# Where the leading score maxima stand in the projection's last group

### Which function is being tuned?

```python
# x: [2, 2048, 1024] float32, 32 query heads and 8 key/value heads of 32
x = x + _layernorm(attn(_layernorm(x)))      # attn: qkv projection, rope, block-sparse causal softmax, dense
x = x + _layernorm(ffn(_layernorm(x)))       # ffn: base product plus routed LoRA experts

# in attn
qkv = jnp.einsum('bsh,oh->bso', hidden_states, w_qkv) + b_qkv
q, k = _rope(q, cos, sin), _rope(k, cos, sin)
scores = jnp.einsum('bqhd,bkhd->bhqk', q, k) * SM_SCALE
scores = jnp.where(mask[None, None], scores, jnp.finfo(scores.dtype).min)
probs = jax.nn.softmax(scores, axis=-1)
ctx = jnp.einsum('bhqk,bkhd->bqhd', probs, v)
```

### What does the change do?

The first leading item goes from behind block 2 of row 2 to behind its block 7, five blocks on. Row 2 has one item for three; rows 7 and 8 have three for two (now behind blocks 2, 5 and 7); row 9 keeps two. TensorE's order of items and their number are the same. VectorE's row 8 takes two items for four: the two that stand behind the value blocks of row 9 come behind all rows, with the four already there.

```diff
-        LEAD_AT = {(r, k): 1 for r in range(2, 7) for k in (2, 5, 7)}
-        LEAD_AT |= {(r, k): 1 for r in range(7, QK_TILES) for k in (3, 7)}
+        LEAD_AT = {(2, 7): 1}
+        LEAD_AT |= {(r, k): 1 for r in range(3, QK_TILES - 1) for k in (2, 5, 7)}
+        LEAD_AT |= {(QK_TILES - 1, k): 1 for k in (3, 7)}
         LEAD_AFTER_V = {3: 1, 6: 1, 9: 1}
         LEAD_REDUCED = {r - 1: sum(LEAD_AT.get((r, k), 0) for k in range(KC))
-                        + LEAD_AFTER_V.get(r, 0) * sum(v == r for v in V_AT) for r in range(2, QK_TILES)}
+                        + LEAD_AFTER_V.get(r, 0) * (r < QK_TILES - 1 and sum(v == r for v in V_AT))
+                        for r in range(2, QK_TILES)}
         ROW_AT = 7
```

### Where does the old version spend its time?

How to read it: one execution, slowest core, us unless ns; L and a number is a source line. 1 busy time by engine, 2 the same in 40 slices (tenths; PEclk the granted TensorE clock), 3 DMA queues, 4 the chain that set the end, 5 groups by cost and what they waited for, 6 DMA issues and landing times. The chain is left out here.

```text
span 3153.5 us, 50817 instructions
## 1 busy us (share of the span) xinstructions
PE 3056.8 (97%) x18656; PEld 2161.3 (69%) x18656; DVE 2022.7 (64%) x4894; ACT 1329.7 (42%) x2535; POOL 1700.7 (54%) x1043
## 2 busy tenths in 40 slices
PE   6999999899999999999999999999789999999997
PEld 5888888655555555555555555555479999999996
DVE  7766775576666766666666666666155555555554
ACT  3222222256666666666666666666411111111111
POOL 2222222268878888888878888888612222222221
PEclk9999999899999999999999999999899999999998
DMA  5333333313212232123222232121252222222221
GB/s 181 124 114 122 122 130 108 110 36 84 66 46 70 69 80 64 38 70 83 59 64 58 70 83 59 40 71 52 70 201 79 80 80 80 80 80 80 80 79 37
DMA packets 214040, 259.92 MB, mean 82 GB/s; under 512 B 48160, under 2 KB 131616, under 8 KB 213792
## 3 DMA queue, kind: packets, MB, share of 16 engines
q1 hardware_dynamic: 213792, 256.68, 28.3%
HBM read 165.85 MB, written 90.24 MB: 81 GB/s over the span
## 5 line engine op out<-in xcount | busy, mean ns | idle before, releaser
L1214 ACT ACTIVATE probs<-ps_s 128x512 f32<-128x512 f32 (+2 forms) x1856 | 945.1, 577 | 500.8 <-PE ps_s L1280 474.6
L1154 POOL TENSOR_TENSOR total<-total,probs 128x2048 f32<-128x2048 f32 (+6 forms) x288 | 810.5, 2814 | 27.0 <-POOL total L1154 2.8
L1280 PE MATMUL ps_s<-qp,kp 97*128 97x512 f32 (+3 forms) x2368 | 757.1, 364 | 7.2 <-ACT probs L1214 3.2
L1280 PEld LDWEIGHTS ps_s<-qp,kp 97*128 97x128 f32 x2368 | 425.5, 190 | 283.4 <-ACT probs L1214 146.9
L233 DVE CUSTOM_DVE_ANT_0 masked<-ps_d,mask_diag 128x512 bf16<-128x512 f32 (+3 forms) x667 | 421.9, 638 | 171.9 <-PE ps_d L142 171.1
L1300 PE MATMUL ps_o<-probs,v_a 128*32 128x512 f32 (+7 forms) x4736 | 473.1, 491 | 11.9 <-POOL probs L1127 5.9
L142 PE MATMUL ps_d<-kp,qp 96*128 96x512 f32 (+3 forms) x1178 | 461.5, 395 | 1.8
L237 DVE TENSOR_REDUCE part_max<-ps_d 128x1 f32<-128x512 f32 (+2 forms) x511 | 318.6, 624 | 155.3 <-PE ps_d L142 152.9
L1508 POOL TENSOR_TENSOR rstd<-var_eps,minus_half_f 128x1 f32<-128x1 f32 x96 | 52.9, 551 | 551.4 <-DVE var_eps L1580 551.4
L493 POOL TENSOR_TENSOR swapped<-swapped,cos_sin 128x512 f32<-128x512 f32 x80 | 126.1, 1576 | 360.4 <-DVE swapped L597 360.4
L1140 POOL TENSOR_TENSOR total<-probs 128x1536 f32<-128x1536 f32 (+1 forms) x64 | 275.4, 4303 | 22.6 <-ACT probs L1214 13.5
(11 more groups left out here) (144 smaller groups left out, 5223.5 us busy)
## 6 DMA issues: line engine op xcount, KB each, us to landing
qp<-q_hi SPq DMA_DIRECT2D x128, 256.0 KB, 3.9
xin<-x_dram SPq DMA_DIRECT2D x32, 512.0 KB, 4.0
q_hi<-hi SPq DMA_DIRECT2D x64, 256.0 KB, 2.0
q_lo<-lo SPq DMA_DIRECT2D x64, 256.0 KB, 2.3
qp<-q_lo SPq DMA_DIRECT2D x64, 256.0 KB, 4.6
o_all<-o_sb SPq DMA_DIRECT2D x64, 256.0 KB, 2.5
ctx_t<-o_all SPq DMA_DIRECT2D x32, 512.0 KB, 6.4
inv<-inv_sums SPq DMA_DIRECT2D x128, 128.0 KB, 5.9
```

The costliest lines, as they stand in the source:

```text
L1154: pool.tensor_tensor(into, into, probs[gs % 4][:, :, at:at + end - start], ALU.add).then_inc(added, 1)
L1214: act.activation(probs[gs % 4][:, h, cols], ps_s[tile % 3][:, cols], ACT.Exp).then_inc(exp_done, 1)
L1280: mm = pe.matmul(ps_s[tile % 3][:, at:at + end - start], kp[w // UPB % 2][0:3 * HD + 1, key * P:(key + 1) * P], qp[w % 4][0:3 * HD + 1, h, ...
```

### What were the times without the change?

| | |
|---|---|
| median of 3 runs | 3155.32 us (3153.68 to 3155.43) |
| profiled execution | 3155.3 us, span 3153.5 us |
| TensorE busy | 3056.8 us (97%) |
| VectorE busy | 2022.7 us (64%) |
| ScalarE busy | 1329.7 us (42%) |
| GpSimd busy | 1700.7 us (54%) |
| first and last leading score matmul | 548.6 and 616.2 us into the span |
| first score matmul of `attend` | 618.62 us |

### What was predicted before the run?

TensorE was taken to bound the last group through its rows and VectorE the projection's end. Gains of 2.3 us (load wait) and 3.5 us (tail, net) sum to 5.8 us, giving 3149.4 us, range 3147.3 to 3151.9.

### Faster or slower?

New time over old: 0.9977, so close to no change.

| | before | after |
|---|---|---|
| median of 20 runs | 3155.48 us | 3148.73 us |
| ratio, with 95% interval | | 0.9977 (0.9968 to 0.9986) |
| profiled execution | 3155.3 us, span 3153.5 us | 3148.1 us, span 3146.3 us |
| swap of row 1 to the first score matmul of `attend` | 545.31 to 618.62: 73.31 us | 544.69 to 611.51: 66.82 us |
| first score matmul to the last eight products with the totals (they sum the softmax's rows) | 1639.53 us | 1639.50 us |

The kernel is faster by 6.75 us by the medians; by the ratio it is 7.3 us, with an interval of 4.4 to 10.1. One of the 20 executions of the kernel before took 3720.44 us; it is a slow one, and the ratio leaves it out. The swap of row 1 is VectorE's last work ahead of the first place that the diff touches. Counted from it, the attention stage begins 6.49 us earlier, and the two stretches behind it are as long as before within 0.1 us.

The account below looks back on a forecast made before the run.

Parts of the forecast that it names:

- Step 1: At the first leading chunk of the last group, TensorE's wait for the queries' load goes: 2.3 us gained, VectorE follows.
- Step 2: VectorE, without waits of 1.30 and 2.86 us, starts row 9 some 5.1 us earlier; 7.2 us to leftover reductions either way.
- Step 3: At the projection's end, six reductions take about 4.2 us for 2.6: 1.6 us back, 3.5 us net.
- Step 4: VectorE bounds the projection's end, scores starting about 0.9 us after its last reduction; the last stores should not limit.
- Step 5: Stages behind the projection merely shift by the sum of 5.8 us, giving 3149.4 us.
- The feared way to the slower side: ScalarE's delay before row 7 reaches the stores, disturbing attention's waits: some 12 us lost, about 3162 us; slower 0.04.
- Same within 0.2%: Whole kernel's time stays within 0.2% of before, bound at 3149.0 us; chance 0.51, against 0.45 for faster.

### Why was the prediction right, and where it was off?

**The main cause.** The kernel became 6.75 us faster (ratio 0.9977, 0.9968 to 0.9986), because two separate waits in the last projection group went. In the traces of before and after, the attention stage begins 6.49 us earlier, counted from VectorE's swap of row 1 in that group. Of this, 2.40 us are TensorE's wait for the queries' load, and 4.09 us lie behind row 9: VectorE's wait for chunks behind the last value blocks. Without it VectorE takes up row 9 5.16 us sooner; 1.46 us go back to two more reductions at the end, and 0.44 us come on top because the last value store no longer ends the projection. Each part made alone gave its share: the changed places alone 2.41 us, VectorE's changed order alone 4.09 us from the last chunk of row 9 on. The sum is 6.50, so the parts add up at the start of the stage. By the totals they gained 0.9 and 3.6 us for 6.75 together; each of these gains is known only within about 3 us, so the totals neither confirm the sum nor speak against it.

**Step 1, TensorE gains 2.3 us and VectorE follows.** Right: 2.40 us measured.

**Step 2, row 9 starts 5.1 us earlier on VectorE, and 7.2 us from there to the leftovers.** Right. Counted from the reduction of row 9's last chunk, the swap of row 9 came after 6.72 us before (601.19 to 607.91) and after 1.56 us now (598.17 to 599.73), 5.16 us sooner. The stretch behind it takes 7.24 us for 7.19.

**Step 3, six reductions take 4.2 us for 2.6.** Right in kind and nearly in size: 4.06 us for 2.60, so 1.46 us given back for 1.6 forecast.

**Step 4, VectorE bounds the end of the projection.** This step failed for the kernel before. The next stage began 2.71 us after the issue of the last value store, both there and with the changed places alone. A product of 0.42 us put behind VectorE's last reduction left the stretch from the last chunk of row 9 to the first scores at 17.85 us for 17.86; in the changed kernel the same product moved the stage by 0.32 us. So the end passed from the store to VectorE, which gave 0.44 us more than a sum over VectorE's times. The forecast asked only whether the stores would limit the new kernel, and not whether they limited the old one. With 0.1 us each from steps 1 and 3, this makes up the difference between the forecast 5.8 and the 6.5 us at the stage's start.

The last two value stores, of 128 KB each and issued by SyncE's queue, took 2.2 us from issue to landing in the median. The Trainium skill, in the page "DMA: Bandwidth & Descriptors", section "Anatomy of one DMA — SWDGE (gpsimd) path", puts a fixed cost of about 2.0 us on each DMA that GpSimd issues, most of it the receipt from the target memory. The traces are near that figure, on SyncE's queue too.

**Step 5, the later stages merely shift.** Right for the two profiled executions: the attention stage took 1639.50 us for 1639.53, and what follows it 895.29 for 895.35. With VectorE's order alone the stage took 1640.24 us. As a rule it is too simple. With the changed places alone the stage took 1644.01 us in its profiled execution, and with 12 idle-filling matmuls in the whole change 1645.35 us. In each, TensorE was busy through a window of 8 us at 1.2 GHz (0.50) in which the kernel before ran at 0.98 and the changed kernel at 0.84. The changed places alone gained 0.9 us by the medians (ratio 0.9996, 0.9988 to 1.0005) where their share was 2.4 us. That the clock took the rest is likely but not shown. The mean granted clock of each execution hints at it: in those at 0.988 or more the places alone took 3152.55 us (5 of 11) for 3155.05 in the kernel before (12 of 21), 2.50 us less; in the others 3156.76 for 3157.85. What decides which clock a given execution gets stays open. Filling TensorE's longest standstill ahead of the stage made it no faster.

**The feared way to the slower side**, about 3162 us, was a delay of ScalarE, which takes row 7 only after the transpose in row 8. The delay did occur and cost nothing. VectorE waited 2.5 us for ScalarE ahead of that row, for 1.3 before, yet at the last chunk of row 9 it again waited 1.04 us for TensorE, for 1.10 before.

**Time and chances.** 3149.4 us was forecast and 3148.73 measured, inside 3147.3 to 3151.9. (3155.32 less 5.8 is 3149.5; the forecast is 0.1 us off its own sum.) "Same within 0.2%" was given the better chance, 0.51 to 0.45. The ratio of 0.9977 falls just beyond that bound, while its interval reaches across it. The 0.7 us left out at the stage's start, most of it the store's, decide on which side the estimate lies: 5.8 us are 0.18%, 6.5 us are 0.21%.

### What carries over to other kernels?

When several engines must meet, list for each the last thing that it waits for, the stores in flight too, in the kernel before as well as after: the gain is the difference between two maxima, and may be more or less than what one engine saves. An instruction in a fixed order that waits for work of another engine holds up all that stands behind it; put it behind work that is ready, and count what this leaves at the end, where the two engines may have to take turns (here 1.46 us). To size a small change, measure from a mark just ahead of it to a mark just behind it, since one execution's total holds changes of clock and load times as large as the effect.

### What was not expected of the hardware?

- The same load was waited for by 2.18, 1.69 and 3.61 us in three executions whose code up to there is the same. Only behind the longest did the granted clock fall to 0.50, and the rows behind it took another 1.53 us. In that execution the first chunk began 4.78 us behind the swap of row 1. At its new place it begins 4.51 us behind it, without a wait in all five traces that have the place; by these numbers, an estimate, a load as late as that one would still be waited for, by 0.3 us.
- Keeping TensorE busy ahead of a stage raised the clock there (0.50 to 0.91, 0.74 to 0.99) and left the stage no faster in the profiled executions: 1643.81 us for 1644.01, and 1645.35 for 1639.50. Nor did the medians gain: the ratios to the kernel before were 0.9995 for 0.9996 and 0.9977 for 0.9977. The half-clock stretches come again some 16 to 36 us into the stage.
- The Trainium skill says in the page "TensorE: Matmul & The Clock Gate", section "What's actually happening", that the ramp to full clock varies from run to run of the same kernel with the phase at its start. That would fit the 11 executions of the kernel with the changed places alone, which took 3152.37 to 3159.73 us at mean granted clocks of 0.989 to 0.984; no run here shows the phase itself.
